# Lighter token loads, a split normalisation, the own batch handled earlier and a reordered tail in an audio-tower layer on 8 cores

## The chip, the cores and the metric

The kernel runs on the 8 cores of one Trainium2 chip. Each core runs the same program on its own copy of the weights; the cores exchange nothing. The metric is the time of one execution, in device microseconds (us) of the slowest core. Before the change the median of 2 runs is 160.4 us (160.22 to 160.59).

A core has five engines that run their own instruction streams and wait for each other through semaphores: TensorE (PE, with its weight loads as PEld), VectorE (DVE), ScalarE (ACT), GpSimd (POOL) and SyncE (SP). Data comes from memory by DMAs that an engine's queue issues and that 16 DMA engines carry.

## The reference, cut to what matters

The input is 8 batches of 375 tokens with 23 features. Three layers follow, each with a residual sum from the second on:

```
h = relu(windows(x, 5 tokens -> 115 features) @ W.T + b)          # 371 tokens x 128 channels per batch
h = (h - mean) * rsqrt(var + 1e-5)                                # mean, var per channel over ALL 8 batches
h = h + nystrom_attention(layer_norm(layernorm(h)) ...)           # per batch, but its landmark part mixes in a
                                                                  # pseudo-inverse scaled by maxima over ALL batches
h = h + (sum_n softmax(scales / (|z - pos_n| + 0.1))_n * (z @ V_n)) @ out_W.T + out_b,   z = layernorm(h)
```

`V` holds 128 matrices of 128 x 128, 8 MB in float32. The statistics of the first layer and the maxima of the pseudo-inverse run over all batches; the rest is per batch. So each core computes the first layer and the landmarks of all 8 batches, and the remainder for one batch, its own, which is laid out as batch 0.

## The kernel before, in words

**Tokens (L277 to L307, L736 to L760, L1121 to L1131).** `win` holds the 115 window features of all batches on 128 partitions, of which 13 are zero padding; `XLOADS` loads it in five DMAs on SP's queue (batches 0, 1, 2 to 3, 4 to 5, 6 to 7). `pack_a`, the token weights, is loaded by ACT's queue under the semaphore `ld_a`. PE multiplies a batch at a time (L307) as its load lands, ACT applies bias and ReLU (L745), DVE takes the statistics of the batch (`bn_stats`, L1121). After the eighth, DVE aggregates (L1123), ACT takes a root (L754), DVE inverts it (L1125) and forms the shift (L1127, `bnr[:, 2:3]`). Then DVE normalises batches 0, 2, 4, 6, 7 (L1131) and ACT batches 1, 3, 5 (L760).

**Centring (L324 to L343, L762 to L790, L1146 to L1165).** For each batch PE multiplies three tiles of 126 tokens by a centring matrix (L333), which turns them token-major; eight batches go round eight PSUM banks in the order `DBANK`. ACT copies each result to `d` (`keep_centred`, L765), DVE squares it with a sum per token (L1151; three instructions a batch), and ACT takes roots of the sums (own batch: L781, L783; batches 1 to 3: `factor_roots(0)`, L771; batches 4 to 7: `factor_roots(1)`). From the roots DVE builds `fold`, the weights of the landmark sums (`folded`, L1138 and L1141). The own batch has a path of its own: DVE scales its `d` to `yn` (L1157 to L1162, after batch 2's squares), PE turns `yn` back (L342, after batch 6's centring and the plain turn of batch 0, L338), and ACT makes `y` from it (L789, after `factor_roots(0)`).

**Landmarks and attention (L345 to L640).** PE multiplies `y` by the value weights (L363), sums the landmarks of batches 0 to 3 (L350), turns them (L357) once ACT has copied them (`keep_sums`, L795, which stands behind `factor_roots(1)` in ACT's stream), and goes on to keys, scores, the pseudo-inverse and the output of the own batch.

**Positions (L645 to L720).** Three tiles of tokens times 128 matrices, in chunks of four matrices. Each chunk is three matmuls (L681 to L683), so 96 chunks. DVE weighs and adds 16 or so of each tile's 32 chunks into accumulators itself (L1479); ACT weighs the others into a ring of four buffers (`zring`, L1011), and POOL adds these into a second accumulator (L1112, signals `accp`). The last tile's sums are not added up by DVE: `sum_and_turn_out` (L702) turns all parts on PE into one PSUM bank, 14 transposes (L700) that add up there, and these stand in PE's stream in the order POOL's accumulator (waits for `accp`), the ring's last full buffer (waits for `z_act`), two quarters of DVE's accumulator, half a ring buffer, and DVE's other two quarters. Then ACT copies, PE multiplies by `out_W` (L696), DVE finishes (L1511) and SP stores.

The order of the work is written out by hand in each engine's block; nothing reorders it. The constants `YTAFTER`, `DBANK` and `XLOADS` set the places that the change moves.

Of the kernel before, what the change touches and what calls it, by code (L numbers as in the profile page):

```python
# [17 lines left out]
ALU = mybir.AluOpType  # L18
# [6 lines left out]
B, T, CTX, DIN = 8, 371, 5, 23  # L25
KW = CTX * DIN
HEADS, DH, M = 8, 64, 64
PAIRS = HEADS // 2
# [6 lines left out]
LEAD = PAD % L  # L35
# [15 lines left out]
GRP = 4  # L51
# [7 lines left out]
XLOADS = (slice(0, 1), slice(1, 2), slice(2, 4), slice(4, 6), slice(6, 8))  # L59
YTAFTER = 6  # L60
DBANK = (2, 3, 6, 7, 0, 1, 2, 3)
# [13 lines left out]
def audio_tower(nc, win_in, pack_a_in, pack_b_in, pack_c_in, pack_d_in, wqkt_in, rows_in, vw, out):  # L75
    with ExitStack() as ctx:
# [123 lines left out]
        def tile(i):  # L200
            return slice(i * TILE, (i + 1) * TILE)

        def cols(i, w=P):
            return slice(i * w, (i + 1) * w)
# [35 lines left out]
        def additions(i, c):  # L240

            return weighed(i, c)[0] - sum(written(k) for k in range(i + 1))
# [5 lines left out]
        def part(i, g):  # L248

            return acc[R, i % 2, g * GRP:(g + 1) * GRP, :]  # L250
# [27 lines left out]
        def _(sp):  # L278
            for k, b in enumerate(XLOADS):
                sp.dma_start(win[:, b, :], win_in[:, b, :]).then_inc(s[f"ld_x{k}"], 16)  # L280
            sp.dma_start(wqkt[:], wqkt_in).then_inc(s["ld_qk"], 16)
# [13 lines left out]
        def _(pe):  # L295
# [5 lines left out]

            pe.wait_ge(s["ld_a"], 16)
            for b in range(B):
                for k, loaded_now in enumerate(XLOADS):
                    if loaded_now.start == b:
                        pe.wait_ge(s[f"ld_x{k}"], 16)
                pe.matmul(bank[b][:, 0:T], tok_w, win[:, b, :], start=True, stop=True).then_inc(s["tok_mm"], 1)  # L307

# [17 lines left out]
            for b in range(B):  # L326
                pe.wait_ge(s["hn_a" if b % 2 and b < 6 else "hn_v"], b // 2 + 1 + (b == 7))
                if b in (4, 5):
                    pe.wait_ge(s["g_evac"], b - 3)
                if b >= 6:  # L330
                    pe.wait_ge(s["d_evac"], b - 5)
                for i in range(TILES):
                    mm = pe.matmul(bank[DBANK[b]][R, cols(i)], ht[:, b, tile(i)], centre, start=True, stop=True)  # L333
                mm.then_inc(s["d_mm"], 1)
                if b == YTAFTER:
                    pe.wait_ge(s["d_evac"], 5)
                    for i in range(TILES):
                        t = pe.transpose(bank[0][R, cols(i)], ht[:, 0, tile(i)], ident)  # L338
                    t.then_inc(s["plain_mm"], 1)
                    pe.wait_ge(s["yn_done"], 1)  # L340
                    for i in range(TILES):
                        t = pe.transpose(bank[6][:, tile(i)], yn[R, i, :], ident[R, R])  # L342
                    t.then_inc(s["yt_mm"], 1)  # L343

# [359 lines left out]
            def sum_and_turn_out(i):  # L704

                act_chunks = weighed(i, CHUNKS - 1)[0]
                n = additions(i, CHUNKS - 1) - 1
                pe.wait_ge(s["accp"], n)
                turned_in([part(i, 1)[:, j, :] for j in range(GRP)], start=True)
                pe.wait_ge(s["z_act"], act_chunks)  # L710
                turned_in([zring[R, n % ZR, cols(j)] for j in range(GRP)])
                pe.wait_ge(s["acc_step"], passes(i, CHUNKS - 2))
# [24 lines left out]
        def _(act):  # L737
            act.dma_start(pack_a[:], pack_a_in).then_inc(s["ld_a"], 16)

            act.wait_ge(s["consts"], 1)  # L740
            act.activation(warm[:], eps[:, 0:1], ACT.Sqrt)
            act.wait_ge(s["ld_a"], 16)
            for b in range(B):
# [24 lines left out]
            def factor_roots(g):  # L768
# [15 lines left out]
                .then_inc(s["own_root"], 1)  # L784
            for b in range(2, 7):
                keep_centred(b)
            factor_roots(0)
            act.wait_ge(s["yt_mm"], 1)
            act.activation(y[:, LEAD:LEAD + T], bank[6][:, LEAD:LEAD + T], ACT.Identity, bias=beta, scale=gamma)\  # L789
                .then_inc(s["y_evac"], 1)  # L790
            keep_centred(7)

# [246 lines left out]
        def _(pool):  # L1039
# [10 lines left out]
            pool.memset(inv2[:], 0.0).then_inc(s["zero_inv"], 1)  # L1050
            pool.wait_ge(s["ld_a"], 16)
            pool.wait_ge(s["ld_b"], 16)
# [62 lines left out]
        def _(dve):  # L1115
# [3 lines left out]
            for b in range(B):  # L1119
# [5 lines left out]
            dve.reciprocal(bnr[:, 1:2], bnr[:, 0:1]).then_inc(s["bn_step"], 1)  # L1125
            dve.wait_ge(s["bn_step"], B + 2)
            dve.scalar_tensor_tensor(bnr[:, 2:3], bnmv[:, 0:1], -1.0, bnr[:, 1:2], ALU.mult, ALU.mult)\  # L1127
                .then_inc(s["bn_step"], 1)
            dve.wait_ge(s["pads"], 1)
            for b in (0, 2, 4, 6, 7):  # L1130
                dve.tensor_scalar(ht[:, b, LEAD:LEAD + T], ht[:, b, LEAD:LEAD + T], bnmv[:, 0:1], bnr[:, 1:2],  # L1131
                                  ALU.subtract, ALU.mult).then_inc(s["hn_v"], 1)

# [13 lines left out]
            for b in range(B):  # L1147
# [5 lines left out]
                ins.then_inc(s["var"], 1)  # L1153
                if b == 2:

# [26 lines left out]
            dve.wait_ge(s["betas"], 1)  # L1182
            dve.wait_ge(s["ld_a"], 16)
            landmarks_kept(0)
# [381 lines left out]
```

## Time and profile before

| | before |
|---|---|
| median of the runs | 160.4 us (160.22, 160.59) |
| the profiled execution's own time | 160.09 us |
| span of its slowest core, first to last instruction | 158.3 us (the cores: 157.7 to 158.3) |
| granted TensorE clock, slowest core | 0.999 |
| busy share: PE, PEld, DVE, ACT, POOL | 94, 71, 78, 74, 48% |
| DMA moved | 21.02 MB |

The span begins with a stage that waits for the tokens, to about 14 us; then centring and landmarks to about 36 us, the pseudo-inverse and the attention to about 88 us, and the positions to the end. The profiled time is 1.8 us more than the span of the slowest core: what lies around the instructions. Rows of the trace are quoted below; in a timeline row the first number is the start in us from the span's start, the second the time in us, and what stands in brackets is the engine's idle time just before, and what ended it.

### The profile page before, as it was taken

How to read it: one execution, taken by the hardware profiler on the slowest of the kernel's cores; microseconds unless marked ns; L12 is line 12 of the kernel's file. 1: busy time of each engine (PE TensorE's matmuls, PEld its weight loads, DVE VectorE, ACT ScalarE, POOL GpSimd, SP SyncE). 2: the span in 40 equal slices, each digit the busy share in tenths (PEclk: the TensorE clock that was granted, in tenths of full speed). 3: DMA queues.
4: the chain of work that ended last, by engine and by line, in shares of the span. 5: the costliest groups of instructions: out<-in, count | busy, mean ns of one | idle time of the engine just before them, and what ended most of it. 6: DMA issues, size and time to landing. Idle time of an engine off the chain costs nothing.

```text
span 158.3 us, 3762 instructions; the slowest of 8 cores (157.7 to 158.3 us)
## 1 busy us (share of the span) xinstructions
PE 149.0 (94%) x1268; PEld 112.8 (71%) x1268; DVE 124.1 (78%) x412; ACT 117.2 (74%) x358; POOL 75.3 (48%) x84
## 2 busy tenths in 40 slices
PE   7877989999999989999999899999999999999993
PEld 3335956767666766888888688888887887777871
DVE  0247898798999869665447899998999897999880
ACT  3256978768679787854289999888888878887770
POOL 4005930046010222206000049999699986988960
PEclk9999999999999999999999999999999999999999
DMA  5999999999999999999980000000000000000000
GB/s 121 209 279 316 308 296 302 331 321 335 315 211 222 207 217 213 213 215 217 215 172 4 0 4 2 0 2 6 0 0 0 0 16 0 2 4 2 0 16 16
DMA packets 4312, 21.02 MB, mean 133 GB/s; under 512 B 466, under 2 KB 1605, under 8 KB 2117
## 3 DMA queue, kind: packets, MB, share of 16 engines
q0 software_dynamic: 2304, 16.78, 43.1%
q1 hardware_dynamic: 1845, 3.94, 9.1%
q8 instruction: 10, 0.16, 0.4%
q10 hardware_dynamic: 144, 0.07, 0.2%
q14 instruction: 9, 0.07, 0.1%
HBM read 20.59 MB, written 0.19 MB: 131 GB/s over the span
## 4 chain that ended last, share of the span: by engine, by line
PE 58%; POOL 10%; ACT 9%; DVE 8%; DMA 5%; issue 4%; SPq 1%; POOLq 1%; ACTq 0%; DVEq 0%
POOL acc L1112 10%; PE bank L681 9%; PE bank L683 9%; PE bank L682 9%; PE bank L445 6%; DMA win<-win_in 5%; PE bank L390 5%; PE bank L363 2%; PE bank L627 2%; PE bank L381 2%; PE bank L454 1%; ACT v_lo L838 1%; PE bank L497 1%; PE bank L508 1%; PE bank L700 1%
## 5 line engine op out<-in xcount | busy, mean ns | idle before, releaser
L1112 POOL TENSOR_TENSOR acc<-acc,zring 126x512 f32<-126x512 f32 x41 | 53.9, 1330 | 24.4 <-ACT zring L1011 22.1
L1011 ACT ACTIVATE zring<-bank,fa 126x128 f32<-126x128 f32 x168 | 47.3, 393 | 8.7 <-PE bank L683 8.5
L1479 DVE SCALAR_TENSOR_TENSOR acc<-bank,fa,acc 126x128 f32<-126x128 f32 x182 | 49.2, 339 | 2.8 <-PE bank L683 2.7
L681 PE MATMUL bank<-v_hi,xhi 128*126 128x512 f32 x95 | 38.1, 401 | 0.5 <-DVE acc L1476 0.5
L683 PE MATMUL bank<-v_hi,xlo 128*126 128x512 f32 x95 | 37.6, 396 | 0.0
L682 PE MATMUL bank<-v_lo,xhi 128*126 128x512 f32 x95 | 37.4, 394 | 0.0
L681 PEld LDWEIGHTS bank<-v_hi,xhi 128*126 128x126 f32 x95 | 17.7, 187 | 5.0 <-issue 0.9
L683 PEld LDWEIGHTS bank<-v_hi,xlo 128*126 128x126 f32 x95 | 17.7, 186 | 4.3
L682 PEld LDWEIGHTS bank<-v_lo,xhi 128*126 128x126 f32 x95 | 17.7, 187 | 4.1
L1073 POOL DMA_DIRECT2D v_lo<-vw x8 | 7.1, 1007 | 21.8 <-ACT v_lo L838 21.8
L838 ACT ACTIVATE v_lo<-v_hi 128x512 fp32r<-128x512 f32 x22 | 12.8, 629 | 0.1
L1121 DVE BATCH_NORM_STATS2 bnst<-ht 128x6 f32<-128x371 f32 x8 | 4.4, 548 | 8.6 <-ACT ht L745 8.3
L1056 POOL DMA_DIRECT2D v_hi<-vw x8 | 4.6, 590 | 11.4 <-DMA pack_b<-pack_b_in 11.3
L745 ACT ACTIVATE ht<-bank,pack_a 128x371 f32<-128x371 f32 x8 | 4.5, 570 | 6.2 <-PE bank L307 6.0
L390 PE MATMUL bank<-landmarks,g_k 128*128 128x256 f32 x32 | 8.1, 392 | 0.0
L307 PE MATMUL bank<-win,pack_a 128*128 128x371 f32 x16 | 6.0, 494 | 1.5 <-DMA win<-win_in 1.5
L390 PEld LDWEIGHTS bank<-landmarks,g_k 128*128 128x128 f32 x32 | 5.7, 189 | 1.8 <-issue 1.2
L1093 POOL TENSOR_TENSOR e<-e,s 126x512 f32<-126x512 f32 x3 | 3.1, 1040 | 7.4 <-DVE s L1319 7.4
L333 PE MATMUL bank<-pack_b,ht 128*126 128x128 f32 x48 | 5.8, 277 | 0.9 <-DVE ht L1131 0.9
L1083 POOL COPY a_own<-big_a 128x512 f32<-128x512 f32 x1 | 0.6, 629 | 12.0 <-DVE big_a L1196 12.0
L333 PEld LDWEIGHTS bank<-pack_b,ht 128*126 128x126 f32 x48 | 5.5, 189 | 1.1 <-issue 1.0
L445 PEld LDWEIGHTS bank<-pS 64*64 64x64 f32 x128 | 4.3, 134 | 2.6 <-issue 0.9
(227 smaller groups left out, 267.7 us busy)
## 6 DMA issues: line engine op xcount, KB each, us to landing
v_hi<-vw POOLq DMA_DIRECT2D x8, 1024.0 KB, 17.5
v_lo<-vw POOLq DMA_DIRECT2D x8, 1024.0 KB, 18.2
pack_c<-pack_c_in SPq DMA_DIRECT2D x1, 1152.0 KB, 12.3
win<-win_in SPq DMA_DIRECT2D x3, 371.0 KB, 7.3
wqkt<-wqkt_in SPq DMA_DIRECT2D x1, 512.0 KB, 9.5
win<-win_in SPq DMA_DIRECT2D x2, 185.5 KB, 3.3
rows<-rows_in SPq DMA_DIRECT2D x1, 192.0 KB, 12.0
pack_b<-pack_b_in SPq DMA_DIRECT2D x1, 190.5 KB, 9.6
```

The source lines that it names most:

```text
L307: pe.matmul(bank[b][:, 0:T], tok_w, win[:, b, :], start=True, stop=True).then_inc(s["tok_mm"], 1)
L333: mm = pe.matmul(bank[DBANK[b]][R, cols(i)], ht[:, b, tile(i)], centre, start=True, stop=True)
L390: mm = pe.matmul(bank[4 + p][:, cols(q, 256)], g_k[:, q * PAIRS + p, :], landmarks[:, 4 * n:4 * n + 4, :], start=True, stop=True)
L445: mm = pe.matmul(to[r, cols(p, M)], left[r, p, :], right(r, p), start=True, stop=True)
L681: pe.matmul(to[R, :], xhi[:, i, :], v_hi[:, cols(c, GRP), :], start=True, stop=False)
L682: pe.matmul(to[R, :], xhi[:, i, :], v_lo[:, cols(c, GRP), :], start=False, stop=False)
L683: pe.matmul(to[R, :], xlo[:, i, :], v_hi[:, cols(c, GRP), :], start=False, stop=True)\
L838: act.activation(v_lo[:, cols(c, GRP), :], v_hi[:, cols(c, GRP), :].bitcast(F32), ACT.Copy, scale=-1.0)\
L1011: ins = act.activation(to, product_bank(i, c)[R, cols(j)], ACT.Copy, scale=fa[R, i, GRP * c + j:GRP * c + j + 1])
L1073: pool.dma_start(v_lo[:, cols(k, n), :], vw[:, cols(k, n), :], accum_op=ALU.add).then_inc(s[f"ld_v{k}"], 16)
L1112: pool.tensor_tensor(to, to, zring[R, n % ZR, :], ALU.add).then_inc(s["accp"], 1)
L1479: dve.scalar_tensor_tensor(to, prod, w, to, ALU.mult, ALU.add).then_inc(s["acc_step"], 1)
```

## The change

Four things change.

1. The five token loads carry 112 of the partitions instead of 128; the last three of the 115 rows come for all batches in one DMA on ACT's queue, behind `pack_a`, under the same semaphore `ld_a`. Its waits (PE, ACT, POOL, DVE) go from 16 to 32. The matmul reads 115 partitions, so the 13 padding rows are not loaded.
2. The first normalisation (batch 0) is split: columns for the first tile of 126 tokens, then the shift for ACT, then the rest. PE waits for the first piece before tile 0, and for the second before tile 1.
3. DVE handles the own batch (`yn`) after batch 1's squares instead of batch 2's. PE turns `yn` after batch 5's centring instead of after batch 6's; the plain turn of batch 0 stays behind batch 6. ACT makes `y` before it copies batch 6 and before `factor_roots(0)`.
4. In the tail PE turns the ring's buffer first and POOL's accumulator second.

```diff
+FULL = KW // 16 * 16
-YTAFTER = 6
+YTAFTER, PLAINAFTER = 5, 6
+FIRST = TILE - LEAD
         def _(sp):
             for k, b in enumerate(XLOADS):
-                sp.dma_start(win[:, b, :], win_in[:, b, :]).then_inc(s[f"ld_x{k}"], 16)
+                sp.dma_start(win[0:FULL, b, :], win_in[0:FULL, b, :]).then_inc(s[f"ld_x{k}"], 16)
...
-            pe.wait_ge(s["ld_a"], 16)
+            pe.wait_ge(s["ld_a"], 32)
-                pe.matmul(bank[b][:, 0:T], tok_w, win[:, b, :], start=True, stop=True).then_inc(s["tok_mm"], 1)
+                pe.matmul(bank[b][:, 0:T], tok_w[0:KW, :], win[0:KW, b, :], start=True, stop=True).then_inc(s["tok_mm"], 1)
...
             for b in range(B):
-                pe.wait_ge(s["hn_a" if b % 2 and b < 6 else "hn_v"], b // 2 + 1 + (b == 7))
+                if b:
+                    pe.wait_ge(s["hn_a" if b % 2 and b < 6 else "hn_v"], b // 2 + (2 if b % 2 == 0 or b == 7 else 1) + (b == 7))
...
                 for i in range(TILES):
+                    if b == 0 and i < 2:
+                        pe.wait_ge(s["hn_v"], i + 1)
                     mm = pe.matmul(bank[DBANK[b]][R, cols(i)], ht[:, b, tile(i)], centre, start=True, stop=True)
                 mm.then_inc(s["d_mm"], 1)
                 if b == YTAFTER:
+                    pe.wait_ge(s["d_evac"], 3)
+                    pe.wait_ge(s["yn_done"], 1)
+                    for i in range(TILES):
+                        t = pe.transpose(bank[6][:, tile(i)], yn[R, i, :], ident[R, R])
+                    t.then_inc(s["yt_mm"], 1)
+                if b == PLAINAFTER:
                     pe.wait_ge(s["d_evac"], 5)
                     for i in range(TILES):
                         t = pe.transpose(bank[0][R, cols(i)], ht[:, 0, tile(i)], ident)
                     t.then_inc(s["plain_mm"], 1)
-                    pe.wait_ge(s["yn_done"], 1)
-                    for i in range(TILES):
-                        t = pe.transpose(bank[6][:, tile(i)], yn[R, i, :], ident[R, R])
-                    t.then_inc(s["yt_mm"], 1)
...
+                pe.wait_ge(s["z_act"], act_chunks)
+                turned_in([zring[R, n % ZR, cols(j)] for j in range(GRP)], start=True)
                 pe.wait_ge(s["accp"], n)
-                turned_in([part(i, 1)[:, j, :] for j in range(GRP)], start=True)
-                pe.wait_ge(s["z_act"], act_chunks)
-                turned_in([zring[R, n % ZR, cols(j)] for j in range(GRP)])
+                turned_in([part(i, 1)[:, j, :] for j in range(GRP)])
...
             act.dma_start(pack_a[:], pack_a_in).then_inc(s["ld_a"], 16)
+            act.dma_start(win[FULL:KW], win_in[FULL:KW]).then_inc(s["ld_a"], 16)
...
-            for b in range(2, 7):
+            for b in range(2, 6):
                 keep_centred(b)
-            factor_roots(0)
             act.wait_ge(s["yt_mm"], 1)
             act.activation(y[:, LEAD:LEAD + T], bank[6][:, LEAD:LEAD + T], ACT.Identity, bias=beta, scale=gamma)\
                 .then_inc(s["y_evac"], 1)
+            keep_centred(6)
+            factor_roots(0)
             keep_centred(7)
...
+            normalised(0, 0, FIRST)
             dve.scalar_tensor_tensor(bnr[:, 2:3], bnmv[:, 0:1], -1.0, bnr[:, 1:2], ALU.mult, ALU.mult)\
                 .then_inc(s["bn_step"], 1)
+            normalised(0, FIRST, T)
+            for b in (2, 4, 6, 7):
+                normalised(b)
...
-                if b == 2:
+                if b == 1:
                     dve.wait_ge(s["own_root"], 1)
```

**PE, batches 5 to 7 of the centring.** `bank0<-pack_b,ht` at L338 is the plain turn, `bank6<-pack_b,yn` the turn of `yn`, the other `pack_b,ht` rows are the centring of one batch each, and `bank1<-pack_c,y` is the first use of `y`. Before:

```order
L333 MATMUL bank1<-pack_b,ht 126x128 [waits g_evac,hn_a]
L333 MATMUL bank1<-pack_b,ht 126x128 x2
L333 MATMUL bank2<-pack_b,ht 126x128 [waits d_evac,hn_v]
L333 MATMUL bank2<-pack_b,ht 126x128 x2
L338 MATMUL bank0<-pack_b,ht 126x128 [waits d_evac]
L338 MATMUL bank0<-pack_b,ht 126x128 x2
L342 MATMUL bank6<-pack_b,yn 128x126 [waits yn_done]
L342 MATMUL bank6<-pack_b,yn 128x126 x2
L333 MATMUL bank3<-pack_b,ht 126x128 [waits d_evac,hn_v]
L333 MATMUL bank3<-pack_b,ht 126x128 x2
L363 MATMUL bank1<-pack_c,y 126x512 [waits y_evac,d_evac,pads,ld_c]
```

Now:

```order
L338 MATMUL bank1<-pack_b,ht 126x128 [waits g_evac,hn_a]
L338 MATMUL bank1<-pack_b,ht 126x128 x2
L344 MATMUL bank6<-pack_b,yn 128x126 [waits yn_done,d_evac]
L344 MATMUL bank6<-pack_b,yn 128x126 x2
L338 MATMUL bank2<-pack_b,ht 126x128 [waits d_evac,hn_v]
L338 MATMUL bank2<-pack_b,ht 126x128 x2
L349 MATMUL bank0<-pack_b,ht 126x128 [waits d_evac]
L349 MATMUL bank0<-pack_b,ht 126x128 x2
L338 MATMUL bank3<-pack_b,ht 126x128 [waits d_evac,hn_v]
L338 MATMUL bank3<-pack_b,ht 126x128 x2
L370 MATMUL bank1<-pack_c,y 126x512 [waits y_evac,d_evac,pads,ld_c]
```

The turn of `yn`, with its wait, now stands ahead of batch 6's centring (`bank2`), the plain turn and batch 7's centring (`bank3`).

**ACT, from the own batch's roots on.** `d<-bank...` are the copies of the centred batches 2 to 7, `lnt<-lnt` with 126x9 is `factor_roots(0)`. Before:

```order
L783 ACTIVATE r0<-lnt,eps 126x3
L765 ACTIVATE d<-bank6 126x384 [waits d_mm]
L765 ACTIVATE d<-bank7 126x384 [waits d_mm]
L765 ACTIVATE d<-bank0 126x384 [waits d_mm]
L765 ACTIVATE d<-bank1 126x384 [waits d_mm]
L765 ACTIVATE d<-bank2 126x384 [waits d_mm]
L771 ACTIVATE lnt<-lnt,eps 126x9 [waits var]
L789 ACTIVATE y<-bank6,pack_a 128x371 [waits yt_mm]
L765 ACTIVATE d<-bank3 126x384 [waits d_mm]
```

Now:

```order
L791 ACTIVATE r0<-lnt,eps 126x3
L773 ACTIVATE d<-bank6 126x384 [waits d_mm]
L773 ACTIVATE d<-bank7 126x384 [waits d_mm]
L773 ACTIVATE d<-bank0 126x384 [waits d_mm]
L773 ACTIVATE d<-bank1 126x384 [waits d_mm]
L796 ACTIVATE y<-bank6,pack_a 128x371 [waits yt_mm]
L773 ACTIVATE d<-bank2 126x384 [waits d_mm]
L779 ACTIVATE lnt<-lnt,eps 126x9 [waits var]
L773 ACTIVATE d<-bank3 126x384 [waits d_mm]
```

`y` has moved ahead of one copy and of `factor_roots(0)`, which now also stands behind the copy of batch 6.

**PE, the tail.** `acc` behind `accp` is POOL's accumulator, the four `zring` transposes the ring's buffer. Before:

```order
L654 MATMUL bank4<-v_hi,xlo 126x256
L700 MATMUL bank6<-pack_b,acc 128x126 [waits accp]
L700 MATMUL bank6<-pack_b,acc 128x126 x3
L700 MATMUL bank6<-pack_b,zring 128x126 [waits z_act]
L700 MATMUL bank6<-pack_b,zring 128x126 x3
L700 MATMUL bank6<-pack_b,acc 128x126 [waits acc_step]
```

Now:

```order
L661 MATMUL bank4<-v_hi,xlo 126x256
L707 MATMUL bank6<-pack_b,zring 128x126 [waits z_act]
L707 MATMUL bank6<-pack_b,zring 128x126 x3
L707 MATMUL bank6<-pack_b,acc 128x126 [waits accp]
L707 MATMUL bank6<-pack_b,acc 128x126 x3
L707 MATMUL bank6<-pack_b,acc 128x126 [waits acc_step]
```

The wait for POOL stands behind four transposes instead of ahead of all 14.

## Rows read from the trace of the kernel before

**Rows 1.** All cores: span in us and mean granted clock, the slowest.

```profile
core 3: 158.3 us, clock 0.999
```

**Rows 2.** Chain that ended last, core 3, in order of time: start, us, what.

```profile
2.60 8.59 DMA win<-win_in
```

**Rows 3.** Timeline of core 3, the tokens: start, us, engine, line, instruction, idle before.

```profile
0.72 0.39 ACTq L738 DMA_DIRECT2D pack_a<-pack_a_in  x1
...
6.21 1.13 ACT L745 ACTIVATE ht<-bank,pack_a 128x371 f32<-128x371 f32 x2 [3.56 <-PE bank L307]
...
7.40 0.92 PEld L307 LDWEIGHTS bank<-win,pack_a 128*128 128x128 f32 x4 [1.27 <-DMA win<-win_in]
...
11.23 0.92 PEld L307 LDWEIGHTS bank<-win,pack_a 128*128 128x128 f32 x4 [0.82 <-DMA win<-win_in]
...
13.97 0.37 DVE L1123 BATCH_NORM_AGGREGATE bnmv<-bnst 128x2 f32<-128x48 f32 x1
```

**Rows 4.** Timeline of core 7, the same stage.

```profile
8.43 4.01 PE L307 MATMUL bank<-win,pack_a 128*128 128x371 f32 x12 [1.51 <-DMA win<-win_in]
...
13.67 0.37 DVE L1123 BATCH_NORM_AGGREGATE bnmv<-bnst 128x2 f32<-128x48 f32 x1
```

**Rows 5.** The page's DMA parts: queue, packets, MB, share; issue, KB, us to landing.

```profile
q1 hardware_dynamic: 1845, 3.94, 9.1%
...
pack_a<-pack_a_in ACTq DMA_DIRECT2D x1, 65.5 KB, 3.0
```

**Rows 6.** One stretch of core 3: busy by engine, clock, DMA share, GB/s.

```profile
4.50:5.00 0.50, 0.50 (x3) 0.26 (x2) 0.00 (x0) 0.00 (x0) 0.00 (x0) 1.00 0.26 12
```

**Rows 7.** Timeline of ACT, core 3.

```profile
15.10 0.70 ACT L760 ACTIVATE ht<-ht,bnr 128x371 f32<-128x371 f32 x1
...
16.53 0.49 ACT L765 ACTIVATE d<-bank 126x384 f32<-126x384 f32 x1 [0.25 <-PE bank L333]
...
18.64 0.29 ACT L783 ACTIVATE r<-lnt,eps 126x3 f32<-126x3 f32 x1
18.83 2.25 ACT L765 ACTIVATE d<-bank 126x384 f32<-126x384 f32 x5
21.57 0.30 ACT L771 ACTIVATE lnt<-lnt,eps 126x9 f32<-126x9 f32 x1 [0.48 <-DVE big_a L1151]
21.77 0.64 ACT L789 ACTIVATE y<-bank,pack_a 128x371 f32<-128x371 f32 x1
...
24.70 0.30 ACT L771 ACTIVATE lnt<-lnt,eps 126x12 f32<-126x12 f32 x1 [0.30 <-DVE big_a L1151]
```

**Rows 8.** Timeline of DVE, core 3.

```profile
14.98 0.85 DVE L1131 TENSOR_SCALAR ht<-ht,bnmv,bnr 128x371 f32<-128x371 f32 x2
...
19.34 0.29 DVE L1151 SCALAR_TENSOR_TENSOR big_a<-d 126x128 f32<-126x128 f32 x1 [0.58 <-ACT d L765]
...
20.22 0.68 DVE L1162 TENSOR_SCALAR yn<-d,lnt 126x128 f32<-126x128 f32 x3
20.82 0.28 DVE L1151 SCALAR_TENSOR_TENSOR big_a<-d 126x128 f32<-126x128 f32 x1
```

**Rows 9.** Timeline of PE and PEld, core 3, centring and landmarks.

```profile
19.73 0.82 PE L333 MATMUL bank<-pack_b,ht 128*126 128x128 f32 x6
...
22.67 1.09 PE L363 MATMUL bank<-pack_c,y 128*126 128x512 f32 x2 [0.51 <-ACT y L789]
...
25.43 0.31 PEld L357 LDWEIGHTS bank<-pack_b,big_a 128*128 128x128 f32 x3 [0.65 <-ACT big_a L795]
```

**Rows 10.** Timeline of core 3, the tail.

```profile
151.75 1.14 ACT L1011 ACTIVATE zring<-bank,fa 126x128 f32<-126x128 f32 x4 [0.25 <-PE bank L683]
...
152.45 1.64 DVE L1479 SCALAR_TENSOR_TENSOR acc<-bank,fa,acc 126x128 f32<-126x128 f32 x6 [0.27 <-PE bank L683]
...
152.84 0.28 PE L654 MATMUL bank<-v_hi,xlo 128*126 128x256 f32 x1
...
153.34 0.65 PE L700 MATMUL bank<-pack_b,acc 126*128 126x126 f32 x4 [0.23 <-POOL acc L1112]
```

More of the change, by code:

```diff
@@ L738, in _ @@
             act.dma_start(pack_a[:], pack_a_in).then_inc(s["ld_a"], 16)
+            act.dma_start(win[FULL:KW], win_in[FULL:KW]).then_inc(s["ld_a"], 16)
             act.wait_ge(s["consts"], 1)
             act.activation(warm[:], eps[:, 0:1], ACT.Sqrt)
-            act.wait_ge(s["ld_a"], 16)
+            act.wait_ge(s["ld_a"], 32)
             for b in range(B):
@@ L1050, in _ @@
             pool.memset(inv2[:], 0.0).then_inc(s["zero_inv"], 1)
-            pool.wait_ge(s["ld_a"], 16)
+            pool.wait_ge(s["ld_a"], 32)
             pool.wait_ge(s["ld_b"], 16)
@@ L1126, in _, with normalised @@
             dve.wait_ge(s["bn_step"], B + 2)
+            dve.wait_ge(s["pads"], 1)
+            def normalised(b, first=0, last=T):
+                at = slice(LEAD + first, LEAD + last)
+                dve.tensor_scalar(ht[:, b, at], ht[:, b, at], bnmv[:, 0:1], bnr[:, 1:2], ALU.subtract, ALU.mult)\
+                    .then_inc(s["hn_v"], 1)
+            normalised(0, 0, FIRST)
             dve.scalar_tensor_tensor(bnr[:, 2:3], bnmv[:, 0:1], -1.0, bnr[:, 1:2], ALU.mult, ALU.mult)\
                 .then_inc(s["bn_step"], 1)
[L1129 to L1132, printed above, removed]
+            normalised(0, FIRST, T)
+            for b in (2, 4, 6, 7):
+                normalised(b)
             def folded(g):
@@ L1182, in _ @@
             dve.wait_ge(s["betas"], 1)
-            dve.wait_ge(s["ld_a"], 16)
+            dve.wait_ge(s["ld_a"], 32)
             landmarks_kept(0)
```

## The prediction

> **What bounds the kernel now.** I looked first at the cores: the slowest takes 158.3 us at a granted clock of 0.999 [rows 1], which is the higher of the two levels, 2.4 GHz. No term below comes from the clock. The chain of waits then tells where the path lies. It starts with one transfer, the token loads, from 2.60 us for 8.59 us [rows 2]. After that it runs through compute to the last instruction. So work taken off the path early arrives at the end, unless another engine holds the same point; that has to be asked at each place.
>
> The token timeline shows how the loads bind: PE stops for batches 2 and 3 until 7.40 and for batches 6 and 7 until 11.23 us, and DVE aggregates at 13.97, 2.74 us behind the last load [rows 3]. On core 7 the stop that matters is another one. Its batches 2 and 3 come at 8.43, nothing stops PE after that, and the aggregation starts 5.24 us later, at 13.67 [rows 4]. So the aggregation comes at the later of two times: batch 2 landed plus 5.24, or batch 6 landed plus 2.74.
>
> **Part 1, the loads (A).** From its issue the last load took 8.59 us [rows 2], of which 0.5 us was a hole in which next to nothing moved (12 GB/s [rows 6]); the rest is time in which this load and those ahead of it flowed. 112 of 128 rows is an eighth less, 8.09 / 8 = 1.01 us if all of it shrinks. On core 7 it would be (8.43 - 2.60 - 0.5) / 8 = 0.67 us. Then core 3 would aggregate at 12.96 and core 7 at 13.00, so the upper bound for the slowest core is 1.0 us.
>
> The lower bound comes from the three rows themselves. SP's queue carried 3.94 MB in 9.1% of 16 engines' 158.3 us [rows 5], 58 ns per KB, so a row of 11.9 KB takes 0.69 us of one engine. An engine had eight rows and now has seven; three rows can lie on three engines at most, and these have eight again. A load counts as landed when its last engine is done. If those three are last, the last load gains nothing. Worse, they carry the rest rows ahead of batch 2: 36 row-batches up to batch 3 where there were 32, about 4 x 1.48 KB x 58 ns = 0.35 us later. So A lies between -0.35 and 1.0. I take 0.6, nearer the upper end, because 13 of 16 engines are lighter and which engine is late looks accidental: cores 3 and 7 were held up by different loads.
>
> Costed at nothing: the matmul over 115 rows instead of 128 (the same 371 columns stream); ACT's second issue, 0.39 us like its first, while ACT idles 3.56 us before its first ReLU at 6.21 [rows 3]; the longer wait for `ld_a`, as long as the rest rows land before about 5 us. `pack_a` on that queue needed 3.0 us [rows 5], with SP's loads in flight.
>
> **Part 2, the split.** The first piece takes the shift's place, about 0.08 us earlier than the whole normalisation, which starts at 14.98 [rows 8], and has a third of its columns. PE can start about 0.25 us earlier, but tiles 1 and 2 wait for the second piece, so batch 0 is centred about 0.2 us earlier. Against that ACT's normalisation of batch 1 (15.10) gets its shift 0.2 us later, and ACT had only 0.25 us of idle time before copying batch 0 at 16.53 [rows 7]. ACT gains 0.05 us, and DVE is 0.1 late on the other batches: about nothing.
>
> **Part 3, the own batch (B).** These times are in core 3's old frame, without A. DVE idles 0.58 us before batch 2's squares at 19.34 [rows 8], so the previous ones end at 18.76 (18.86 with the split). The second root of the own batch ends at 18.64 + 0.29 = 18.93 [rows 7]. The inversions can therefore fill the hole: `yn`, which starts at 20.22 and takes 0.68, starts at about 19.07 and ends at 19.75. Batch 3's squares, at 20.82 before [rows 8], start near 20.31: DVE is 0.5 us ahead.
>
> PE's six passes for a batch take 0.82 us and overlap the next batch's, about 0.66 us a batch (batch 6 starts at 19.73 [rows 9]). Batch 5 ends near 19.7, so PE waits about 0.1 us for `yn`, turns it by 20.35, and finishes batches 6, 0 (plain) and 7 near 21.85. ACT's five copies from 18.83 on take 2.25 us [rows 7], four of them are through by 20.4, and there `y` starts instead of at 21.77. Then `y` no longer holds PE: its first use of `y`, at 22.67 after 0.51 us of waiting [rows 9], comes at 21.9, when batch 7 is done. That is 0.77 us.
>
> But most of that is stopped one step on. `factor_roots(0)` now stands behind the copy of batch 6 (21.0 to 21.5) and starts near 21.4 instead of 21.57. DVE, ready at 21.58, waits until 21.75 and keeps 0.34 of its 0.5 us. The last squares are what ACT waits for at 24.70 (0.30 us idle), behind that `factor_roots(1)` stands the copy of the landmark sums, and PE waits 0.65 us for this copy at 25.43 [rows 7, 9]. So PE, 0.77 us early, waits again, and everything after 25.43 comes 0.34 us earlier. B = 0.34. Upper bound 0.77, if the squares don't bind; lower bound -0.1, the late start of DVE, if the hole isn't filled.
>
> **Part 4, the tail (C).** PE issues its last product at 152.84 (free 0.12 later) and the first transpose at 153.34, released by POOL. The ring's buffer is done on ACT at 151.75 + 1.14 = 152.89 [rows 10]. Started there, at about 152.97, the four transposes take 0.43 us and end at 153.40, after POOL's end at about 153.3. DVE's last quarter, done at 152.45 + 1.64 = 154.09, is needed 12 transposes of 0.108 after 152.97, at 154.27: no new wait. C = 0.37, between 0 (POOL later than now) and 0.39.
>
> **Sum.** 0.6 + 0.34 + 0.37 = 1.3 us. The profiled execution took 160.09, 1.8 more than its slowest span, so 158.8. The median of the runs is 160.4, 0.3 higher than the profiled one: 159.1 us, 0.8% faster. A measurement of this kernel tells 2% (3.2 us) from no change, so this counts as no change.
>
> **Rivals.**
> *The three engines bind (chance 0.22).* Last landings stay as they are, A = 0: 160.4 - 0.7 = 159.7. For it speaks that the last engine decides and that these three have as many bytes as before. Against it, they have fewer pieces to move, one long row for five short ones, and the cores were held up by different loads, which doesn't look like the same few engines each time. The Trainium skill, "DMA: Bandwidth & Descriptors", section on why a DMA increments its semaphore by 16, gives a queue of SP or ACT the largest number of engines up to 16 that divides the outer size: three rows go to the three lowest engines, 112 rows to all. By that rule the load stays uneven as this rival has it.
>
> *The own batch holds PE (0.1).* PE now waits for `yn` ahead of batches 6 and 7. If `yn` is 0.35 us later than worked out (a later root, a slower turn), batch 6, its copy and `factor_roots(0)` follow, and B is nothing: 159.4. The idle 0.58 us speaks against it.
>
> *The rest rows come late: slower (0.04).* PE can't start batch 0 before `ld_a`. From the first product to the aggregation the eight batches need core 7's 5.24 us for six and 1.13 for two ReLUs more [rows 3, 4], 6.37 us. Landing at t gives t + 6.37. Against 13.97 and with 0.7 us won elsewhere, the kernel gets slower from t = 13.97 + 0.7 - 6.37 = 8.3 us on. If the rows wait behind SP's loads and land at 9.5, it is 160.4 + 1.9 - 0.7 = 161.6; with the last load at 11.23, 163.3. `pack_a`, served while SP's loads were queued, speaks against it.
>
> *The tail doesn't change (0.06).* If POOL ends 0.4 us later relative to PE, C is nothing: 159.5.
>
> The forecast itself has 0.58, with 158.5 to 159.6 for A from 0.2 to 1.0 and B from 0.2 to 0.7. The range over all cases is 158.2 to 160.2: A = 1.0 with B = 0.77 gives 158.3, and A = -0.35 with B = 0.2 and C = 0.37 gives 160.2. Faster by over 2%, below 157.2, is beyond all upper bounds together: 0.02. Slower by over 2%, above 163.6, takes the late rows at their worst: 0.02. The rest is 0.96.
>
> **What the new profile would show.** A: PE's stops near 6.9 and 10.3 us and the aggregation near 13.3 on the slowest core; the first product still at about 5.3, else the rest rows were late. Split: PE's first centring 0.6 us or more behind the end of the inversion is a miss. B: no hole on DVE between the second and third batch's squares, `y` before the copy of batch 6, PE's first use of `y` without a wait on ACT, but a wait of some 0.9 us before the turn of the landmark sums. C: the first transpose within 0.15 us of the last product, and no wait for POOL behind it. The forecast is wrong if the aggregation isn't earlier while nothing else moved, or if PE's wait for the landmark copy is gone.

## The result and the profile after

The changed kernel takes 159.26 us (median of 11 runs, 158.85 to 159.5) against 160.28 for the kernel before on the same chip (10 runs): ratio 0.9933, 95% interval 0.9919 to 0.9947, so 1.02 us or 0.7% less. By the bound of 2% this is no change; it is measurable all the same. The profiled execution took 159.34 us. In several runs below some cores had a granted clock of 0.82, so mean spans are taken over the cores at 0.99 or more, with the standard error in brackets.

The cores (span, granted clock), the slowest; it was 158.3 [rows 1]:

```profile
core 1: 157.6 us, clock 1.000
```

The tokens on core 1 of the changed kernel (timeline: start, us, engine, line, instruction, idle before), to be held against [rows 3, 4]:

```profile
1.04 5.42 PE L301 MATMUL bank<-zring 128*128 128x512 f32 x6 [1.04 <-DVE zring L1125]
1.17 0.58 ACTq L746 DMA_DIRECT2D win<-win_in  x1
...
6.30 1.41 PE L309 MATMUL bank<-win,pack_a 115*128 115x371 f32 x4
...
8.06 0.92 PEld L309 LDWEIGHTS bank<-win,pack_a 115*128 115x128 f32 x4 [0.94 <-DMA win<-win_in]
...
9.73 2.18 PEld L309 LDWEIGHTS bank<-win,pack_a 115*128 115x128 f32 x8 [0.74 <-DMA win<-win_in]
...
13.72 0.37 DVE L1132 BATCH_NORM_AGGREGATE bnmv<-bnst 128x2 f32<-128x48 f32 x1
```

PE still stops for batches 2 and 4, at 8.06 and 9.73, and the aggregation at 13.72 is only 0.25 earlier than core 3's 13.97. The first product, at 6.30, follows the warming products without a wait for data; these are three products of zeros (L301) that PE runs while the tokens are on their way. This core is the slowest; the mean over all eight is 13.36, and 13.67 before.

ACT, DVE and PE of the same core from the own batch's roots to the landmarks, to be held against [rows 7 to 9]:

```profile
18.87 0.68 DVE L1178 TENSOR_SCALAR yn<-d,lnt 126x128 f32<-126x128 f32 x3
19.47 0.28 DVE L1167 SCALAR_TENSOR_TENSOR big_a<-d 126x128 f32<-126x128 f32 x1
19.66 0.31 PEld L344 LDWEIGHTS bank<-pack_b,yn 126*128 126x128 f32 x3 [0.30 <-ACT d L773]
...
20.25 0.66 ACT L796 ACTIVATE y<-bank,pack_a 128x371 f32<-128x371 f32 x1
...
20.91 0.49 ACT L773 ACTIVATE d<-bank 126x384 f32<-126x384 f32 x1
...
21.70 1.02 PE L370 MATMUL bank<-pack_c,y 128*126 128x512 f32 x2
...
24.23 0.30 ACT L779 ACTIVATE lnt<-lnt,eps 126x12 f32<-126x12 f32 x1 [0.87 <-DVE big_a L1167]
...
24.45 0.47 ACT L804 ACTIVATE big_a<-bank 128x384 f32<-128x384 f32 x1
...
24.96 0.31 PEld L364 LDWEIGHTS bank<-pack_b,big_a 128*128 128x128 f32 x3 [1.23 <-ACT big_a L804]
```

`yn` comes 5.15 us behind the aggregation (6.25 before), `y` 6.53 behind it, and the first use of `y` (L370) has no bracket: nothing held it. What PE gained there it waits out at L364, 1.23 us instead of 0.65, for the copy of the landmark sums, and ACT stands 0.87 us ahead of that copy waiting for DVE's last squares.

PE in the tail of the same core, to be held against [rows 10]:

```profile
152.49 0.28 PE L661 MATMUL bank<-v_hi,xlo 128*126 128x256 f32 x1
152.60 0.64 PE L707 MATMUL bank<-pack_b,zring 126*128 126x126 f32 x4
153.08 0.81 PE L707 MATMUL bank<-pack_b,acc 126*128 126x126 f32 x6
```

The first transpose comes 0.11 us behind the last product (0.50 before), and POOL's accumulator follows without a wait.

Between fixed points the time splits as follows. Means over cores, us, with the standard error in brackets in the last column:

| stretch | before | after | part |
|---|---|---|---|
| start to aggregation | 13.46 | 13.17 | loads: -0.29 (0.09) |
| aggregation to the first key product (L397; L390 before) | 12.95 | 12.62 | split and own batch: -0.33 (0.02) |
| key products to the last position product | 125.8 | 126.0 | not touched: +0.2 (0.1) |
| last product to first transpose | 0.51 | 0.11 | tail: -0.40 (0.01) |
| first transpose to end | 4.97 | 4.96 | unchanged |

The first row is pooled: 24 cores with loads of 128 rows, 40 with the changed loads, from all traces below. The other rows are the 8 cores of the trace before and the 16 of two traces of the changed kernel. The three parts make 1.02 us; with the 0.2 us that came back in a stretch that the change doesn't touch, all rows make about 0.85. The mean span fell by 0.86 us (below), the time of the slowest core by 1.02. So it is chance that the three parts make just the 1.02.

### The profile page after: what moved, and what is told of

It reads as the page before. It is cut to its first block, busy times and chain, and to the rows that moved or that the text cites. A ratio compares the mean times of both kernels' runs of the same rounds, so it can differ in the third digit from the quotient of the medians.

```text
span 157.6 us, 3766 instructions; the slowest of 8 cores (156.7 to 157.6 us)
## 1 busy us (share of the span) xinstructions
PE 149.5 (95%) x1268; PEld 113.2 (72%) x1268; DVE 124.3 (79%) x413; ACT 116.9 (74%) x358; POOL 75.3 (48%) x84
## 4 chain that ended last, share of the span: by engine, by line
PE 65%; DVE 9%; ACT 8%; POOL 5%; DMA 5%; issue 4%; SPq 1%; ACTq 0%; DVEq 0%; POOLq 0%
PE bank L688 11%; PE bank L690 11%; PE bank L689 11%; PE bank L452 6%; POOL acc L1121 5%; PE bank L397 5%; DMA win<-win_in 5%; PE bank L338 3%; PE bank L634 2%; PE bank L309 2%; PE bank L388 2%; PE bank L461 1%; ACT v_lo L847 1%; PE bank L504 1%; DVE big_a L1167 1%
## 5 line engine op out<-in xcount | busy, mean ns | idle before, releaser
L397 PE MATMUL bank<-landmarks,g_k 128*128 128x256 f32 x32 | 8.1, 392 | 0.0
L397 PEld LDWEIGHTS bank<-landmarks,g_k 128*128 128x128 f32 x32 | 5.7, 189 | 1.8 <-issue 1.2
L338 PE MATMUL bank<-pack_b,ht 128*126 128x128 f32 x48 | 6.1, 279 | 0.7 <-DVE ht L1140 0.7
L301 PE MATMUL bank<-zring 128*128 128x512 f32 x6 | 5.4, 1077 | 1.0 <-DVE zring L1125 1.0
L338 PEld LDWEIGHTS bank<-pack_b,ht 128*126 128x126 f32 x48 | 5.7, 189 | 0.9 <-issue 0.8
```

The lines of the kernel that those rows point to most:

```text
L301: pe.matmul(bank[7][:], zring[:, 0, 0:P], zring[:, 0, None, 0:P].to_broadcast([P, 4, P]), start=True, stop=True)
L397: mm = pe.matmul(bank[4 + p][:, cols(q, 256)], g_k[:, q * PAIRS + p, :], landmarks[:, 4 * n:4 * n + 4, :], start=True, stop=True)
```

## Experiments

### Each part alone

Part 1 alone (the load lines of the diff, the waits for `ld_a` and the product over 115 rows, on the kernel before):

> Part 1 alone: 112-row token loads and one load of three rows, all else as before. Theory (the loads shorten the token stage, but less than the 0.6 us of the prediction): 0.2 to 0.4 us faster than before, about 160.0; on most cores the aggregation starts 0.2 to 0.4 us earlier. Rival (the three engines that carry the rest rows bind): within 0.1 us of before, about 160.3, and the whole gain of the change comes from parts 3 and 4.

Parts 2 and 3 alone (the changed kernel with the old loads and tail):

> Parts 2 and 3 alone: split normalisation and the own batch after batch 1's squares, loads and tail as before. Theory: 0.34 us faster, about 159.95, with PE waiting some 1.2 us (weight loads) for the landmark copy. Rival (the own batch now holds PE, or the squares don't bind): 0 us, about 160.3, or 0.77 us, about 159.5.

Part 4 alone (the four lines of `sum_and_turn_out`):

> Part 4 alone: the ring's buffer turned first in the tail. Theory: 0.35 us faster, about 159.95; the first transpose follows the last product by 0.12 to 0.15 us instead of 0.50, and PE doesn't wait for POOL afterwards. Rival (POOL still decides): under 0.1 us, about 160.25, with a wait for POOL behind the fourth transpose.

And 112 rows without the rest DMA; the last three features are left out of the sum:

```diff
-sp.dma_start(win[:, b, :], win_in[:, b, :])
+sp.dma_start(win[0:FULL, b, :], win_in[0:FULL, b, :])
-pe.matmul(bank[b][:, 0:T], tok_w, win[:, b, :], ...)
+pe.matmul(bank[b][:, 0:T], tok_w[0:FULL, :], win[0:FULL, b, :], ...)
```

> Token loads of 112 rows with no load for the last three rows and a product over 112 rows: the last three of the 115 features are left out, so the output isn't the reference's; all else as before. Theory (all engines are alike, the eighth less in bytes is worth 0.2 to 0.5 us): 0.0 to 0.2 us faster than the run with the rest rows, about 159.9. Rival (the three engines with the rest rows bind there): 0.6 to 1.0 us faster than before, about 159.5, where the run with the rest rows gains nothing.

| mean span, us | cores | value | against before |
|---|---|---|---|
| before | 106 | 157.67 (0.05) | |
| loads alone | 26 | 157.55 (0.07) | -0.12 (0.09) |
| split and own batch alone | 44 | 157.25 (0.06) | -0.42 (0.08) |
| tail alone | 34 | 157.44 (0.09) | -0.23 (0.10) |
| 112 rows, no rest rows | 82 | 157.48 (0.05) | -0.19 (0.07) |

The three parts sum to -0.77 (0.20), the change as a whole to -0.86 (0.07) in later runs: within the error they add, and none is seen to take from another. The own batch and the tail agree with the forecast within the error (0.37 for the tail is 1.4 errors off), the loads do not: 0.12, where even the 0.2 to 0.4 expected of this run was less than the forecast. And the rest rows aren't why: without them the gain is 0.19, against 0.12 with them. A core of that run shows what stops PE then:

```profile
5.14 1.41 PE L308 MATMUL bank<-win,pack_a 112*128 112x371 f32 x4
...
7.50 0.93 PEld L308 LDWEIGHTS bank<-win,pack_a 112*128 112x128 f32 x4 [1.55 <-DMA win<-win_in]
...
10.52 0.92 PEld L308 LDWEIGHTS bank<-win,pack_a 112*128 112x128 f32 x4 [0.83 <-DMA win<-win_in]
...
13.26 0.37 DVE L1124 BATCH_NORM_AGGREGATE bnmv<-bnst 128x2 f32<-128x48 f32 x1
```

The first product is early (5.14), and still the last pair arrives at 10.5. That is core 1's timeline; each of a load's 16 engines reports to its semaphore by itself, and from all cores these times (us, means) come out:

| token loads | cores | first product | batch 1 in | batches 2, 3 in | last load: last packet ends | last load: 16 reports, mean | last of them | aggregation |
|---|---|---|---|---|---|---|---|---|
| 128 rows | 24 | 5.85 | 4.87 | 7.70 | 10.20 | 9.43 | 10.55 | 13.46 |
| 112 + 3 rows | 40 | 5.99 | 5.28 | 7.42 | 9.58 | 9.15 | 10.30 | 13.17 |
| 112 rows | 8 | 5.66 | 4.72 | 7.33 | 9.44 | 8.99 | 10.17 | 13.04 |
| 64 rows | 8 | 5.99 | 5.14 | 6.19 | 7.58 | 7.61 | 8.33 | 12.55 |

With 112 rows, with or without the rest, the bytes are through 0.6 to 0.8 us earlier. But the engines' reports come only 0.28 to 0.44 earlier on average, and the last of them 0.25 to 0.38. With the rest rows the first of the 16 reports comes 0.23 us earlier than with 128 rows, the last 0.25, and those between 0.22 to 0.37: the reports move together, and no group of three stays behind. Between the last packet and the last report lie 0.35 us with 128 rows and 0.7 with fewer. What fills this lag isn't settled; packets of the next load, `wqkt`, are in flight there, but no run took them away.

### Half the rows; the split undone; the landmark copy first

Half the rows (64 of 115 features, the others left out; otherwise the kernel before):

> The kernel before with token loads of 64 of the 128 rows and a product over 64 rows, no load for the rest: the other 51 of the 115 features are left out, so the output isn't the reference's. Theory (the token stage shrinks with the bytes, after a fixed start of some 5 us, and below that the first product, at 5.1 to 6.3 us when the warming products end, sets a floor at 6.4 us after it): PE's stops for loads vanish or lie before 7.5 us, aggregation at 11.5 to 12.7 instead of about 13.5, 1.0 to 1.6 us faster than before, about 158.9. Rival (the loads' time doesn't depend on rows, but on the other cores or the number of loads): last load still at 9 us or later, under 0.5 us faster.

The mean span is 0.80 (0.08) less than before, the time 0.9958 of it (0.9939 to 0.9978): less than the 1.0 to 1.6 us expected. Core 3:

```profile
1.04 4.96 PE L300 MATMUL bank<-zring 128*128 128x512 f32 x6 [1.04 <-DVE zring L1117]
...
5.93 4.67 PEld L308 LDWEIGHTS bank<-win,pack_a 64*128 64x128 f32 x16 [0.98 <-issue]
5.93 4.95 PE L308 MATMUL bank<-win,pack_a 64*128 64x371 f32 x15
...
12.42 0.37 DVE L1124 BATCH_NORM_AGGREGATE bnmv<-bnst 128x2 f32<-128x48 f32 x1
```

No stop for a load is left: the products run through from 5.93, and the aggregation comes 6.5 us behind the first one. The loads alone would have allowed about 11.5: the latest of batch 2 landed plus 5.24, batch 4 plus 4.0 and batch 6 plus 2.74. The first and the last are the times from product to aggregation in [rows 4] and [rows 3], and 4.0 is halfway between them. So there is a floor under the loads, the end of the warming products plus 6.5 us. With 112 + 3 rows it is the later bound on few cores (5 or 6 of 40) and costs 0.03 us on average.

The normalisation in one piece, the rest as changed:

> The changed kernel with the first normalisation in one piece, as before. Theory (the split is worth nothing, since ACT's and DVE's streams lose 0.1 to 0.2 us for PE's 0.25): as the changed kernel within 0.1 us. Rival (the earlier start of PE counts): 0.2 us slower.

The change once more, beside it:

> The changed kernel once more, beside the runs below: 0.7 to 1.1 us faster than before, about 159.3.

The mean spans are 156.74 (0.06) in one piece and 156.73 (0.06) split, from 157.59 (0.04) before. The split starts the centring 0.2 us earlier (1.45 us behind the aggregation, 1.66 in one piece) and the first key product 0.07 (0.04); nothing of that shows at the end.

ACT's copy of the landmark sums ahead of the second group of roots, the rest as changed:

```diff
-            factor_roots(1)
             keep_sums(0, 7)
+            factor_roots(1)
```

> The changed kernel with ACT's copy of the first landmark sums ahead of factor_roots(1) instead of behind it. Theory (B is only 0.34 us because PE, early, waits for this copy, and the copy waits for DVE's last squares): a further 0.4 to 0.5 us faster than the changed kernel, about 158.8, and PE's wait of 1.2 us at the turn of the landmark sums falls to 0.1 or nothing. Rival (DVE's own work behind the squares binds, not the copy): as the changed kernel, within 0.1 us, with DVE late for the landmarks.

The mean span is 156.16 (0.08), 0.57 (0.10) less than with the change alone; the time is 158.85 us, 0.9923 of before (0.9901 to 0.9945). Its core 6:

```profile
23.31 0.49 ACT L804 ACTIVATE big_a<-bank 128x384 f32<-128x384 f32 x1 [0.21 <-PE bank L357]
...
23.86 0.53 PEld L364 LDWEIGHTS bank<-pack_b,big_a 128*128 128x128 f32 x3 [0.39 <-ACT big_a L804]
23.97 0.30 ACT L779 ACTIVATE lnt<-lnt,eps 126x12 f32<-126x12 f32 x1 [0.16 <-DVE big_a L1167]
```

The copy now waits for PE (L357) instead of for DVE's squares, PE's wait shrinks from 1.23 to 0.39 us (0.1 or nothing was expected), and the first key product comes 12.13 us behind the aggregation instead of 12.62. This is the gain that the prediction saw PE lose "one step on": between aggregation and first key product 0.82 us are won in all, where the prediction's upper bound for B was 0.77.

### Two warming products, regrouped loads

Two warming products with half the rows:

```diff
-WARMERS = 3
+WARMERS = 2
```

> The kernel before with token loads of 64 rows (51 of the 115 features left out, as in the run with three warming products) and two warming products instead of three. Floor theory: with half the rows the token stage was set by PE's first product (5.99 us on average, aggregation 6.56 us later on every core), which waited for the third warming product and not for data; the loads alone would have allowed an aggregation at about 11.5. Two warming products end at about 4.5, so the first product comes 1.0 to 1.4 us earlier and the aggregation 0.7 to 1.1 earlier (11.5 to 11.9), and the mean span falls by as much, from 0.8 under the kernel before to 1.5 to 1.9 under it. Rival, the warming is what raises the clock: with two, the first token products run at the lower level, and what the first product gains is lost by the fourth batch: within 0.3 us of the run with three. Rival, the loads are the bound even at half the rows: no change at all, aggregation at 12.5.

In five executions 29 of the 40 cores have spans around 155.7, as the floor theory has it (1.9 us less than before), but 11 have about 160.5, some in every execution; the time is 162.35 us, ratio 1.0164 (1.0122 to 1.0205). Cores 5 and 4 of one execution, tokens:

```profile
1.04 3.38 PE L300 MATMUL bank<-zring 128*128 128x512 f32 x4 [1.04 <-DVE zring L1117]
4.36 5.80 PE L308 MATMUL bank<-win,pack_a 64*128 64x371 f32 x16
11.38 0.37 DVE L1124 BATCH_NORM_AGGREGATE bnmv<-bnst 128x2 f32<-128x48 f32 x1
```

```profile
1.04 3.78 PE L300 MATMUL bank<-zring 128*128 128x512 f32 x4 [1.04 <-DVE zring L1117]
5.06 9.61 PE L308 MATMUL bank<-win,pack_a 64*128 64x371 f32 x15 [0.24 <-DMA win<-win_in]
8.29 0.33 PEld L308 LDWEIGHTS bank<-win,pack_a 64*128 64x128 f32 x1 [0.29 <-issue]
```

On core 5 the products follow the warming ones directly and take 5.80 us. On core 4 PE waited 0.24 us for the first load, and every product then takes twice as long (1.24 us a batch, a weight load 0.33 us) for all eight batches; the aggregation is at 16.51. The wait isn't what decides: cores 6 and 7 were slow without one. The trace's records of the granted clock tell the slow cores from the others: their first record, at 1.00, begins at 17.23, 17.42 and 16.48 us (cores 4, 6, 7), on cores 0 to 3 at 4.3 to 5.2 (core 5 has none), and on each of these cores the weight loads take 0.19 us from there on. So both the floor theory and its rival, a clock that rises later, hold on different cores. The third warming product costs about a microsecond; in the twelve traces with three, the first record begins by 7.3 us on every core that has one.

Two warming products with the change and the copy first:

> The changed kernel with ACT's copy of the landmark sums ahead of the second group of roots (as in the earlier run), and two warming products instead of three. Load theory: with 112 rows the token stage is set by the landings of batches 2, 4 and 6 (13.09 by the landings, aggregation at 13.17), and the third warming product costs 0.03 to 0.08 us on average: mean span within 0.1 us of the run with three (156.2, 1.4 under the kernel before). Rival, the first product holds the stage on these kernels too: 0.3 us or more faster. Rival, without the third product the clock rises later and the token products are slower: 0.2 us or more slower.

The mean span is 156.05 (0.09), 0.1 (0.1) less than with three, as the load theory says. One of six runs took 162.07, with a core at 160.3 that this mean leaves out (156.14 (0.12) with it). That core's granted clock is 0.979 where the slow cores above read 0.998 to 1.000; no trace of that execution exists, so it is not shown whether this is the same risk.

The loads regrouped on the same kernel (`XLOADS` as batches 0 to 2, 3 to 4, 5, 6, 7):

> The changed kernel with the copy of the landmark sums ahead of the second group of roots, and the five token loads regrouped: batches 0 to 2, 3 to 4, 5, 6, 7 instead of 0, 1, 2 to 3, 4 to 5, 6 to 7. Same rows, same bytes, same number of loads. Theory that the last engine of each landing decides: a batch waits for the slowest engine of its own load and no longer for its partner; by the landings of the earlier runs the aggregation comes at the latest of 12.75 (first load at 6.35 + 6.4), 12.8 (batch 4 at 8.2 + 4.62) and 12.4 (single loads), so 12.8 instead of 13.17, and the mean span falls by 0.3 to 0.4 us, to 1.7 under the kernel before. Rival, the flow of the bytes as a whole decides: the aggregation stays near 13.1 and the span within 0.1 us. Rival, the first load of three batches lands after 6.7: the first product is late on every core and the span is 0.1 to 0.5 us longer.

156.22 (0.09) against 156.16: no change, where 0.3 to 0.4 us less was expected. The last report comes earlier (9.83), the first load of three batches later than assumed (6.15 on average, up to 7.0), and with it the first product (6.67): what the last loads gave, the first one took. On all eight cores of the trace the aggregation comes 6.5 to 6.8 us behind the first product, so the first product sets it: the late first load cancels what the single loads gain.

### One load of 115 rows

On the same kernel (the change with the copy first), with the waits for `ld_a` at 16 again:

```diff
-sp.dma_start(win[0:FULL, b, :], win_in[0:FULL, b, :])
+sp.dma_start(win[0:KW, b, :], win_in[0:KW, b, :])
-act.dma_start(win[FULL:KW], win_in[FULL:KW])
```

> The changed kernel with the copy of the landmark sums ahead of the second group of roots, and the token loads in one piece of 115 rows each: no DMA for rest rows, `ld_a` waits at 16 again. It asks whether the 112 + 3 of the change is needed. Theory that rows are spread over all 16 engines whatever their number: 7 or 8 rows an engine, as with 112 and 128; batch 1 lands at 4.8 instead of 5.28, the last load at 10.2 to 10.5, the aggregation at 13.0 to 13.4, the time 158.5 to 159.2 us. Rival, 115 rows go to a few engines only: with 5 engines an engine has 23 rows where it had 7, at 0.4 to 0.7 us a row the last load lands 6 to 11 us later, and the time is 165 to 170 us. The Trainium skill, "DMA: Bandwidth & Descriptors", section on why a DMA increments its semaphore by 16, has this second rule: the largest number up to 16 that divides the outer size, which is 5 for 115. With one engine (no common divisor used) the last load would land beyond 50 us.

166.93 us, 1.041 of before (1.035 to 1.046). The tokens on core 7, and the same stage by stretches (us; busy time of PE, PEld, DVE, ACT, POOL; granted clock; DMA share; GB/s):

```profile
6.73 0.89 PE L309 MATMUL bank<-win,pack_a 115*128 115x371 f32 x2 [0.64 <-DMA win<-win_in]
11.03 2.84 PE L309 MATMUL bank<-win,pack_a 115*128 115x371 f32 x4 [3.41 <-DMA win<-win_in]
15.33 5.47 PE L309 MATMUL bank<-win,pack_a 115*128 115x371 f32 x8 [1.46 <-DMA win<-win_in]
```

```profile
8.00:10.00 2.00, 0.00 (x0) 0.00 (x0) 0.55 (x1) 0.23 (x1) 0.00 (x0) 1.00 1.07 260
10.00:11.00 1.00, 0.00 (x0) 0.00 (x0) 0.00 (x0) 0.00 (x0) 0.00 (x0) 0.88 1.05 271
11.00:13.00 2.00, 1.97 (x3) 1.17 (x4) 0.00 (x0) 0.33 (x1) 0.00 (x0) 0.50 0.97 245
...
15.00:17.00 2.00, 1.67 (x3) 1.11 (x4) 0.06 (x1) 0.03 (x1) 0.00 (x0) 0.50 0.32 125
...
21.00:23.00 2.00, 1.89 (x32) 1.70 (x32) 1.13 (x4) 0.98 (x3) 2.00 (x5) 1.00 0.20 81
```

From 15 us on the DMA share is 0.32, as much as five of sixteen engines make. Each load's semaphore got five reports as its data came in, where the loads of 112 rows got sixteen. The last load lands at 17.44 on average instead of 10.24, 7.2 us later. The Trainium skill's rule on the largest divisor ("DMA: Bandwidth & Descriptors", section on why a DMA increments its semaphore by 16) gives five engines for 115, and the trace agrees. A second loss came behind it: PE stood idle for 3.4 us, the granted clock fell from 1.00 to 0.50 (from 2.4 to 1.2 GHz), and the last eight passes took 5.47 us. So the change's 112 + 3 is needed: one load of 115 rows costs 8 us (158.85 with 112 + 3).

## Why the prediction was right or wrong

**Total.** 1.3 us forecast, 1.02 measured; 159.1 us forecast, 159.26 measured, inside the range. "No change" by 2% held. That the time is off by only 0.16 us owes something to luck: the forecast starts from 160.4 (two runs), the kernel before takes 160.28 over ten. Two slips in the working changed nothing: core 7's batches 2 and 3 came by a load issued at 1.66 and not at 2.60, and the terms named for the forecast's own low end give 158.3, not 158.5.

**The loads (A): mis-sized.** 0.6 forecast, 0.1 to 0.3 measured (0.12 by spans of the part alone, 0.29 by the aggregation). The step that failed is "8.09 / 8 = 1.01 us if all of it shrinks", with the choice of 0.6 near that end. The packets did end 0.62 us earlier (10.20 to 9.58), but 0.37 of it went into the longer lag to the last report, which PE waits for. The term was taken from the start of a transfer to its landing, and part of that is not transfer. "The first product still at about 5.3" missed too: 6.30 on the slowest core, 5.99 on average (5.85 before), since on many cores it follows the warming products. "The aggregation near 13.3 on the slowest core" came to 13.72, and PE's stops there to 8.06 and 9.73, where 6.9 and 10.3 stood.

**Three engines bind (rival).** Its gain, 0.7 us, is about as near to the measured 1.02 as the forecast's 1.3, but its mechanism fell: without the rest rows the loads gain as little, 0.19 (0.07), and no three of the 16 reports stay behind. What it says of the spread is so: on `ld_a` the trace has the 16 reports for `pack_a`, one step at 1.8 us when the rest rows were issued, and three reports more, as for a load on three engines. That these rows delay the first loads, part of the lower bound, is there too: batch 1 lands 0.41 us later. The warming products mostly hide it.

**The split.** About nothing forecast, nothing measured at the end; the 0.2 us at the first centring were right.

**The own batch (B).** 0.34 forecast, 0.33 measured. `yn`, `y`, the first use of `y` and the new wait of PE came within 0.1 us of the forecast places, but for that wait, 1.23 us where 0.9 stood. One wait was not foreseen: the turn of `yn` starts at 19.66 after 0.30 us of waiting, released by ACT's copy that frees its bank (L344 above), while `yn` was done at 18.87 + 0.68 = 19.55. So the bank held it for 0.1 us at most. That the copy of the landmark sums is what stops the gain is shown by moving it: 0.57 (0.10) us more.

**The tail (C).** 0.37 forecast, 0.40 measured between last product and first transpose; the part alone gave 0.23 (0.10) in spans, too rough to tell it from either.

**Late rest rows, and the own batch holding PE.** Neither happened: `ld_a` was complete at about 5.0 us, on most cores before the warming products ended.

## What to carry to other kernels

A transfer's time from issue to landing doesn't scale with its bytes: ask how much earlier the last engine reports, and what floor lies beneath, here the end of the warming products. Where a chain of engines gains at one point, follow it to the next wait and move what blocks that: 0.33 us of this change became 0.8 to 0.9 us by moving one line. Cut a load to a row count that all DMA engines can share, not to the rows needed: 115 rows in one load took five of them.

## What the runs showed of the hardware

- With three warming products the token products begin anywhere from 5.1 to 6.5 us, since TensorE's weight loads go from 0.34 to 0.19 us at a time that differs from core to core. The trace's first record of the granted clock, at 1.00, begins just there: on the 95 cores that have one (the run of 115 rows aside) no weight load of the warming or token products takes over 0.22 us from then on, and of the 659 before it only 11 take under 0.25, all within 0.12 us of it.
- A granted clock of 1.00 in a view is no measurement where the trace has no record yet. Core 4 with two warming products reads 1.00 in these stretches, with weight loads of 0.33 us, but its first record begins at 17.23 us:

```profile
5.00:7.00 2.00, 1.94 (x3) 1.16 (x4) 0.00 (x0) 0.26 (x1) 0.00 (x0) 1.00 1.06 214
9.00:11.00 2.00, 2.00 (x5) 1.14 (x4) 0.62 (x3) 1.14 (x2) 0.00 (x0) 1.00 1.11 367
```

- In the run of 115 rows the same weight loads take 0.33 us under a recorded 0.50, with the passes 0.62 us apart as on this core, and 0.19 us under a recorded 1.00, with the passes 0.31 apart. So core 4 kept the pace of the lower level, 1.2 GHz; that is read from the pace, as its clock wasn't recorded then.
- Two warming products were enough on 29 of 40 cores; on 11 the token products stayed slow for about 10 us, which made 4.8 us at the end. Why the clock rose late on these and not on the others isn't settled.
- Five DMA engines carried 125 to 136 GB/s, sixteen about 270 (the kernel before, 5.5 to 11 us).
